# Another order of statements in an attention and mixture-of-experts kernel on eight cores

**Profiler page.** How to read it: one execution, slowest core, us unless ns; L and a number is a source line. 1 busy time by engine, 2 the same in 40 slices (tenths; PEclk the granted TensorE clock), 3 DMA queues, 4 the chain that set the end, 5 groups by cost and what they waited for, 6 DMA issues and landing times.

```text
span 107.5 us, 2606 instructions; the slowest of 8 cores (105.9 to 107.5 us)
## 1 busy us (share of the span) xinstructions
PE 99.8 (93%) x817; PEld 90.1 (84%) x817; DVE 75.8 (71%) x304; ACT 61.6 (57%) x165; POOL 42.2 (39%) x90
## 2 busy tenths in 40 slices
PE   6899999659989999999999999999999999999970
PEld 6898389545549997999999959999999999999950
DVE  5697999992498883796583767779739596267382
ACT  4065396858737898728348531836446654936440
POOL 8411300740940307985004844630877710540000
PEclk9999999955799999999999999999999999999998
DMA  2889999400000000000000000000000100010002
GB/s 61 213 224 239 321 302 332 188 6 3 0 0 6 0 0 0 6 0 0 3 0 6 3 0 0 0 0 6 0 3 0 54 4 0 0 49 0 6 33 65
DMA packets 2477, 5.73 MB, mean 53 GB/s; under 512 B 352, under 2 KB 1440, under 8 KB 2208
## 3 DMA queue, kind: packets, MB, share of 16 engines
q1 hardware_dynamic: 2464, 5.57, 17.3%
HBM read 5.05 MB, written 0.52 MB: 52 GB/s over the span
## 4 chain that ended last, share of the span: by engine, by line
PE 80%; DVE 10%; issue 3%; POOL 3%; ACT 1%; POOLq 0%; ACTq 0%
PE pb L1797 24%; PE pb L1781 7%; PE pb L1782 6%; PE pb L1783 6%; PE pa L1632 4%; PE pb L1621 3%; PE pa L1692 3%; PE pb L1716 2%; PE pa L1647 2%; PE pa L1758 2%; DVE xbd L1345 2%; PE pa L1706 2%; POOL hrs L457 2%; PE pa L1675 1%; PE pb L1586 1%
## 5 line engine op out<-in xcount | busy, mean ns | idle before, releaser
L746 ACT ACTIVATE hT<-pb,prm 128x256 f32<-128x256 f32 x64 | 27.6, 472 | 21.1 <-PE pb L1783 11.5
L1797 PE MATMUL pb<-w2s,hT 128*128 128x128 f32 x252 | 32.5, 275 | 0.0
L1797 PEld LDWEIGHTS pb<-w2s,hT 128*128 128x128 f32 x252 | 30.3, 191 | 0.0
L1288 DVE SCALAR_TENSOR_TENSOR acc<-pb,wr,acc 128x128 f32<-128x128 f32 x55 | 16.7, 345 | 6.5 <-PE pb L1797 6.3
L1781 PE MATMUL pb<-xnh,w1l 128*128 128x256 f32 x64 | 21.1, 330 | 0.0
L1783 PE MATMUL pb<-xnh,w1h 128*128 128x256 f32 x64 | 17.9, 280 | 0.0
L1782 PE MATMUL pb<-xnl,w1h 128*128 128x256 f32 x64 | 17.9, 280 | 0.0
L1781 PEld LDWEIGHTS pb<-xnh,w1l 128*128 128x128 f32 x64 | 12.1, 189 | 0.6 <-issue 0.2
L1782 PEld LDWEIGHTS pb<-xnl,w1h 128*128 128x128 f32 x64 | 12.2, 190 | 0.0
L1783 PEld LDWEIGHTS pb<-xnh,w1h 128*128 128x128 f32 x64 | 12.0, 188 | 0.0
L505 POOL TENSOR_TENSOR w1l<-w1f,w1h 128x256 fp32r<-128x256 f32 x8 | 6.1, 779 | 10.1 <-ACT w1h L702 10.1
(11 more groups left out here) (218 smaller groups left out, 204.6 us busy)
## 6 DMA issues: line engine op xcount, KB each, us to landing
w1f<-in_w SPq DMA_DIRECT2D x1, 1024.0 KB, 10.5
w2s<-in_w SPq DMA_DIRECT2D x1, 1024.0 KB, 14.9
vbd<-in_ctx_v SPq DMA_DIRECT2D x1, 792.0 KB, 13.9
xs<-in_x SPq DMA_DIRECT2D x1, 384.0 KB, 4.1
gmat<-in_gens SPq DMA_DIRECT2D x1, 384.0 KB, 5.6
cT<-in_ctx_t SPq DMA_DIRECT2D x1, 384.0 KB, 8.1
out<-res SPq DMA_DIRECT2D x3, 128.0 KB, 1.7
prm<-in_params SPq DMA_DIRECT2D x1, 287.0 KB, 10.6
```

Source lines behind the costliest of these rows:

```text
L746: a.activation(hT[:, e % 2, f, :], pb[:, f, 0:T], ACT.Gelu, bias=b1[:, HF * e + f:HF * e + f + 1]).then_inc(s_h, 1)
L1288: ins = v.scalar_tensor_tensor(out=acc[:, par, c, :], in0=product, scalar=weight, in1=acc[:, par, c, :], op0=ALU.mult, op1=ALU.add)
L1797: ins = m.matmul(output_bank(t, e, c), hT[:, e % 2, f, P * c:P * c + P], w2s[:, HF * e + f, :], start=(f == 0), stop=(f == HF - 1))
```

**Old kernel.**

- time, median of 3 runs: 110.02 us (109.98 to 110.94)
- profiled execution: 109.37 us, span of the slowest core 107.5 us
- spans of the 8 cores: 105.9 to 107.5 us
- busy, of the span: PE 93%, DVE 71%, ACT 57%, POOL 39%
- PE clock: full, but two or three slices of 2.7 us from about 21 us on at half
- chain that ended last: PE 80%, DVE 10%, issue 3%, POOL 3%

**Task.**

```
x = x + mlstm(layernorm(x), ctx, ctx, ...)      # x: 128 x 64 x 128, 4 heads of 32
    gates = [q, k, v] @ (ig, fg) + bias;  log_D = cumsum(log_sigmoid(f)) differences + i, causal
    C = (q k^T / sqrt(32)) * exp(log_D - max);  h = C / max(|sum C|, exp(-max)) @ v
    head norm of h, times outnorm_weight
x = x + ffn(layernorm(x), ...)
    xn = layernorm(x) * gamma + beta
    abel = gelu(xn @ abel_w + abel_b)
    w = softmax of the 2 largest of xn @ moe_gate_w + b, of 8 experts
    moe = sum_e w_e * (gelu(xn @ ew1_e + eb1_e) @ ew2_e + eb2_e)        # 128 -> 256 -> 128
    moe = moe @ expm(gens0) @ expm(gens1) @ expm(gens2)
    gate = sigmoid([abel, moe] @ gc_w + gc_b);  residual + abel * (1 - gate) + moe * gate
```

**Modification.** The order of steps on all four computing engines changes. Besides, the two copies of the normalised input, one statement before, are two (norm_t writes xn, norm_high writes xnh), with a semaphore each; the two zeroed halves of xbd have a semaphore each; a few waits are added where the order no longer implies them. The number of warm_up products stays as it was. Cut to its core:

```diff
 # ScalarE: the two copies
             def norm_t(u):
...
-                for dest in (xnh, xn):
-                    ins = a.activation(dest[:, u % 2, :], pa[:, 0, 0:T], ACT.Identity, bias=lnb[:, 0:1],
-                                       scale=lng[:, 0:1])
-                ins.then_inc(s_xn, 1)
+                a.activation(xn[:, u % 2, :], pa[:, 0, 0:T], ACT.Identity, bias=lnb[:, 0:1], scale=lng[:, 0:1]
+                             ).then_inc(s_xn, 1)
+
+            def norm_high(u):
+                act.wait_ge(s_params, 16)
+                act.wait_ge(s_yT_ps, u + 1)
+                after(act, s_h_ps, HF * E * (u - 1))
+                a.activation(xnh[:, u % 2, :], pa[:, 0, 0:T], ACT.Identity, bias=lnb[:, 0:1], scale=lng[:, 0:1]
+                             ).then_inc(s_xnh, 1)
...
 # VectorE
             start_rows()
-            empty_heads()
             query_stats(0)
-            gate_weights()
             query_moments(0)
             query_variance(0)
-            query_norm(0)
             folded()
             pair_picks(1)
+            query_norm(0)
+            head_picks(0)
+            gate_weights()
             pair_picks(0)
             tile_picks(0)
+            empty_heads()
+            chunk_picks(0)
+            query_stats(2)
+            gate_bias(0)
...
-            series_term(2, 2)
             square_sums(0)
-            least_variance(0)
             head_variance(0)
-            series_term(1, 2)
+            gate_bias(1)
             head_scale(0)
-            gate_bias(1)
...
             decay_rows(1)
+            series_term(2, 2)
+            series_term(1, 2)
+            series_term(1, 3)
+            series_term(2, 3)
+            series_term(0, 2)
             logits_out(0)
             first_peak(0)
             first_keys(0)
             first_rank(0)
             first_hot(0)
-            norm_low(0)
-            series_term(1, 3)
-            series_term(2, 3)
-            decayed(1)
             exp_join(1)
             other_logits(0)
+            second_peak(0)
+            second_keys(0)
+            second_rank(0)
+            norm_low(0)
+            decayed(1)
+            series_term(0, 3)
+            exp_join(0)
...
 # TensorE
             gates(0)
             warm_up(2)
             gates_t(0)
+            warm_up(2)
+            scores(0)
+            each(exp_powers)
             causal(0)
-            warm_up(2)
-            each(exp_powers)
-            scores(0)
             exponents(0)
             transposes(1)
-            least_normalizer(0)
             transposes(2)
             warm_up(1)
             warm_up(1)
-            transposes(3)
-            values(0)
+            least_normalizer(0)
             gates(1)
             warm_up(1)
+            values(0)
+            transposes(3)
             gates(2)
             warm_up(2)
             gates(3)
...
             exponents(1)
+            exponents(2)
             logits(0)
-            exponents(2)
-            scores(1)
+            each(exp_join, 1)
             causal(3)
             exponents(3)
-            each(exp_join, 1)
-            values(1)
+            scores(1)
+            each(exp_join, 0)
             hidden(0, 0, 0)
             hidden(0, 0, 1)
-            each(exp_join, 0)
+            values(1)
             hidden(0, 1, 0)
             hidden(0, 1, 1)
```

More of the change, by code:

```diff
@@ L542, in empty_heads @@
             def empty_heads():
-                g.memset(xbd[:, TILES // 2:TILES], 0.0).then_inc(s_zeros, 1)
+                g.memset(xbd[:, TILES // 2:TILES], 0.0).then_inc(s_zeros[1], 1)
             def empty_rows():
@@ L547, in empty_rows @@
                 g.memset(b2r[:, :, :], 0.0).then_inc(s_empty_rows, 1)
+            empty_gates(0)
+            half_root()
+            empty_heads()
+            query_rstd_first()
+            empty_gates(1)
             scan_rows()
-            empty_gates(0)
+            fixed_beta(0)
             empty_mask()
-            empty_heads()
-            half_root()
-            query_rstd_first()
-            fixed_beta(0)
+            fixed_beta(1)
             fixed_delta(0)
-            fixed_beta(1)
-            empty_gates(1)
+            fixed_delta(1)
             weights_low(0)
-            empty_rows()
+            base_scale(0)
             weights_low(1)
-            fixed_delta(1)
             weights_low(2)
@@ L573, in _ @@
             residual(1)
-            weights_low(6)
+            norm_rstd(1)
+            abel_sum(0)
+            base_scale(1)
             weights_low(7)
-            norm_rstd(1)
-            base_scale(1)
-            base_sum(1)
             gate_abel(0)
             norm_low(1)
+            base_sum(1)
             expert_shares(1)
@@ L780, in _ @@
             softplus(0)
-            gate_rows_of(0)
+            causal_mask()
             query_log()
             query_rstd_later()
+            gate_rows_of(0)
             decay(0)
+            transposed(1)
+            transposed(2)
+            query_heads(1, 0)
+            exp_transposed(0)
             least_normalizer(0)
-            transposed(1)
-            query_heads(1, 0)
+            transposed(3)
+            exp_power(0)
+            head_squares(0)
             query_heads(1, 1)
             query_heads(1, 2)
[L790 to L793, removed]
             head_log(0)
             head_rstd(0)
-            query_heads(1, 3)
+            gate_size(1)
+            gate_exp(1)
+            softplus(1)
             weights_high(0)
@@ L799, in _ @@
             weights_high(2)
[L800 to L803, removed]
             norm_log(0)
             norm_rstd(0)
+            gate_rows_of(1)
+            gate_rows_of(2)
+            least_normalizer(1)
             exp_power(1)
-            gate_rows_of(1)
-            least_normalizer(1)
-            gate_rows_of(2)
+            gate_rows_of(3)
+            query_heads(1, 3)
+            exp_transposed(1)
             norm_t(0)
+            query_heads(2, 0)
+            decay(1)
+            decay(2)
+            norm_high(0)
             weights_high(3)
             weights_high(4)
+            query_heads(2, 1)
             weights_high(5)
[L814 to L817, removed]
             decay(3)
@@ L820, in _ @@
             gelu(0, 0, 1)
+            gelu(0, 1, 0)
+            gelu(0, 1, 1)
+            query_heads(2, 2)
+            weights_high(6)
+            query_heads(2, 3)
             gelu_abel(0)
+            route(0)
             head_squares(1)
[L823 to L827, removed]
             gelu(0, 2, 0)
             gelu(0, 2, 1)
-            query_heads(2, 2)
-            query_heads(2, 3)
+            gelu(0, 3, 0)
+            square_transposed(0)
             query_heads(3, 0)
-            query_heads(3, 1)
-            gelu(0, 3, 0)
             gelu(0, 3, 1)
             gelu(0, 4, 0)
[L837 to L842, removed]
             gelu(0, 4, 1)
             gelu(0, 5, 0)
+            query_heads(3, 1)
+            weights_high(7)
+            query_heads(3, 2)
+            square_transposed(1)
             gelu(0, 5, 1)
-            square_transposed(1)
+            query_heads(3, 3)
             norm_t(1)
+            weights_t(0)
+            norm_high(1)
+            gelu_abel(1)
             gelu(0, 6, 0)
@@ L868, in _ @@
             gelu(1, 4, 1)
+            norm_t(2)
             gelu(1, 5, 0)
@@ L892, in _ @@
             gelu(2, 5, 1)
+            mix_gate(0)
+            norm_high(3)
+            gelu(2, 6, 0)
+            gelu(2, 6, 1)
             gelu_abel(2)
             norm_t(3)
-            gelu(2, 6, 0)
-            gelu(2, 6, 1)
             gelu(2, 7, 0)
@@ L1344, in empty_heads @@
             def empty_heads():
-                v.memset(xbd[:, 0:TILES // 2], 0.0).then_inc(s_zeros, 1)
+                v.memset(xbd[:, 0:TILES // 2], 0.0).then_inc(s_zeros[0], 1)
             start_rows()
-            empty_heads()
             query_stats(0)
-            gate_weights()
             query_moments(0)
             query_variance(0)
-            query_norm(0)
             folded()
             pair_picks(1)
+            query_norm(0)
+            head_picks(0)
+            gate_weights()
             pair_picks(0)
             tile_picks(0)
+            empty_heads()
+            chunk_picks(0)
+            query_stats(2)
+            gate_bias(0)
+            tile_picks(1)
+            query_stats(3)
             head_picks(1)
-            query_stats(2)
+            query_moments(2)
             query_stats(1)
+            query_moments(3)
             query_moments(1)
[L1362 to L1368, removed]
+            query_variance(1)
             log_gates(0)
@@ L1379, in _ @@
             query_norm(3)
+            least_rows(0)
+            series_term(1, 1)
+            series_term(2, 1)
             decayed(0)
+            series_term(0, 1)
+            negative_sums(0)
+            largest_sums(0)
+            head_sums(0)
```

(187 more changed lines are left out.)

105 lines of the change are left out of this document (51 added, 54 removed).

**Predicted.** The prediction took TensorE to bound the kernel from about 33 us to 102 us; an earlier first hidden product gave 110.02 - 1.2 = 108.8 us, with a range of 107.3 to 110.6 us.

**After the run.** Slower: a run takes 1.9% more time than it did.

The new order made the kernel slower: 112.28 us (median, 112.13 to 112.51) against 110.48 us for the old kernel in the same series, a ratio of 1.0187 with a 95% interval of 1.0129 to 1.0246. The forecast was 108.8 us. Times are medians of all executions of one series, while a ratio compares the executions of the two kernels in the same series and leaves out those in which cores of one die ran longer at a lower granted clock, so a ratio does not follow from two times of different series.

What follows compares the result with a forecast made beforehand.

Steps and rivals of the forecast that it cites:

- TensorE bounds the kernel from the first hidden product on: From about 33 us to 102 us TensorE has no idle time, so a first hidden product 1.2 us earlier is handed on.
- The series terms go into VectorE's idle 3.28 us: Before the logits, five series terms fill VectorE's idle stretch, so TensorE's join can follow the logits at about 28.3 us.
- the saving of 1.2 us: At the first hidden product on TensorE: start near 31.9 us in place of 33.12 us.
- The memset of the zeroed tile: At the start, moving VectorE's memset of xbd delays gate_bias(0) and tile 0's heads about half a microsecond, mostly filled by TensorE.
- The clock is worth little: Over the whole kernel, granted clock hardly matters: the core at 0.983 took 106.1 us, one at 0.960 took 105.9 us.
- The strongest way to a slower kernel: The 1.76 us memset delays first exponents and gates of tiles 1 to 3, giving 110.6 us; slower by over 1%: 0.12.

**Why the prediction was wrong.**

**The main cause.** The new order packs VectorE between 26 and 35 us and lets GpSimd compute w1l, the low part of the expert weights, beside it; where both run, VectorE's instructions are stretched, and they were the path to the first hidden product. From the gates of tiles 1 to 3 to that product VectorE's operations took 3.3 us longer than the shortest of their form, against 0.9 us in the old kernel. With w1l cut to 8 of 256 columns in the new kernel, and the zeroing of the rest put where ScalarE was idle, the first hidden product came at 31.98 us instead of 34.31 us and the time fell from 112.28 to 110.46 us. In the profiled executions the last sums came 2.4 us earlier. So about 2.3 us of the new kernel's way to that product is collision. On the chain of waits of the new kernel's slowest core the stretched instructions lost 2.9 us against their length in the cut kernel. The clock does not make the difference: the cut kernel's profiled cores had more of it (0.964 to 0.991), but over all executions its cores above 0.975 took 107.0 us in the median and those of the new kernel 109.45, and the cores below 107.8 and 109.7 us. Single cores that had half the clock at nearly the same times show how the loss varies: 35.04 us for the first hidden product against 32.21 on one, 33.60 against 33.06 on another. The old kernel was not run with this cut; some of its 0.9 us would fall too, so the cut kernel's ratio of 1.006 sets a new order without collision against an old one with it.

In the old kernel two of the w1l subtractions ran while VectorE stood idle, and cost it nothing; in the new one the same two ran beside the keys. The rows of the old kernel's slowest core, with its first join on TensorE:

```profile
22.09 0.81 DVE L1018 TENSOR_TENSOR_SCAN cum<-ones,lf 128x64 f32<-128x64 f32 x1
...
26.68 1.42 POOL L505 TENSOR_TENSOR w1l<-w1f,w1h 128x256 fp32r<-128x256 f32 x2 [3.93 <-ACT w1h L702]
...
31.67 0.91 PE L1675 MATMUL pa<-poly,um 128*128 128x128 f32 x6 [0.39 <-issue]
```

The same join on core 0 of that execution had no idle time ahead of it:

```profile
30.23 0.91 PE L1675 MATMUL pa<-poly,um 128*128 128x128 f32 x6
```

Point by point:

- *TensorE bounds the kernel from the first hidden product on, so an earlier one is handed on whole.* Right in kind: what came later there came later at the end, and in the cut kernel earlier. But the stretch behind was not untouched, it grew from 69.5 to 70.6 us (old: 32.08 to 101.62; new: 34.31 to 104.87), and stayed at 70.5 us in the cut kernel. Where these 1.0 us come from is open: with the old order kept for all that stands behind the gates of tiles 1 to 3 the stretch was 69.5 us, but with the new order up to the hidden products of the first two experts and the old one behind them it was 71.1 us.
- *The series terms go into VectorE's idle 3.28 us, the logits follow at 28.3 us and the first hidden product starts near 31.9 us, 1.2 us saved.* This is the step that failed, and twice. First, the sum had no term for what GpSimd does beside these instructions. Five series terms took 3.57 us beside w1l and 2.67 us without; the two key instructions 1.34 and 0.37 us; the masking of the first choice 0.75 and 0.17 us. Second, the saving of 1.2 us was read from one core, the slowest one, on which TensorE had half the clock until 28.1 us, VectorE idled 3.28 us and the first join waited 0.39 us for the series terms. On the other seven cores VectorE idled 1.74 to 2.28 us and TensorE had no wait ahead of that join, so there was hardly a wait to save. The first hidden product stood at 32.08 us in the median of the cores, and with w1l cut in the new kernel it came at 31.98 us: the clock time that was forecast, but 0.1 us saved and not 1.2. The logits were even later (28.64 us in the median, 27.70 in the old kernel), since the gates came 0.45 us later and TensorE now has exponents(2) ahead of them (this second reason is read from the orders and was not tested). The old kernel had collisions too: on seven cores most of its 0.9 us is one scan (0.81 us for 0.29), which stood ahead of the idle time, and on the slowest core on the chain of waits.
- *The memset of the zeroed tile, moved behind tile_picks(0), costs about half a microsecond, and TensorE mostly fills it.* The size was right, the second half not: with the memset alone put back in the new kernel the first gates came 0.5 us earlier, and so did the first hidden product and the end of the trace.
- *The clock is worth little.* The loss does not come from it: the cores' mean granted clock was 0.967 in the median after (0.963 to 0.969) and 0.963 before (0.960 to 0.984). As a price it was put too low: over six executions of the old kernel, the cores above 0.975 took 106.1 us in the median and the others 106.9, a difference of 0.8 us.
- *The strongest way to a slower kernel was the memset, with 110.6 us.* A slower kernel was given a chance of 0.12, and the mechanism was another: the memset cost 0.5 us, and 110.6 us was still 1.7 us below the measured time.

One thing was not foreseen and makes the runs with parts of the change hard to read: parts of the order can't be judged alone. The new start in the old kernel cost 1.95% (1.04 to 2.87), start and middle together 1.98% (1.38 to 2.58), the whole 1.87% (1.29 to 2.46), and VectorE's middle order alone 3.7% (2.8 to 4.5), the last because TensorE's old order then waited 2.5 us for a step that VectorE did late. Putting the one wait that ended last (xnl) earlier in the new kernel moved the first hidden product by 1.0 us, but not the hidden products of the third expert (38.70 for 38.67 us). And putting ScalarE's first three high copies back ahead of the gates left the first hidden product at 34.58 us, and 2.8 of the 3.3 us of stretching. Which move, if any single one, brings w1l onto VectorE's path is open; that the overlap costs is shown.

The Trainium skill, in SBUF — State Buffer, section "Who interferes with whom", has a mechanism for this: VectorE and GpSimd share a pair of ports, it is taken as an exclusive lock, and a VectorE instruction with two inputs in SBUF contends with a GpSimd instruction that reads SBUF, but a reduction does not. The traces agree: the keys (0.36 and 1.34 us) and the series terms have two such inputs, and GpSimd's subtraction reads SBUF; the reductions kk and m ran beside w1l 39 times in the traces with the whole w1l, and none took over 0.17 us (the shortest 0.15). Two inputs are not the only way to it: the instruction that writes vv has one tensor as input, and took 0.63 us beside w1l and 0.16 us without.

**What to carry to other kernels.**

Before an idle stretch of VectorE is filled, look at what GpSimd does in it: an idle engine can be the room in which the other's work costs nothing, and an instruction's price is its duration beside what it will run beside. A stretched instruction shows in the profile as busy time and not as a wait; compare the durations of one form (same line, same shape) within a trace to find it. And an order is tuned as a whole: move a step on one engine only together with the steps of the others that wait for it, and expect no sum from halves put back. Last, read a saving from all cores: the wait that is to be removed may stand on the slowest core alone.

**What the runs showed of the hardware.**

The stretching goes both ways and depends on the kind of instruction and on which engine starts first. GpSimd's w1l took 0.72 us alone, and two of them took 2.25 us beside VectorE's series terms in the new kernel; those took up to 0.99 us each in place of 0.53 (1.98 us for two in the chain, 2.67 for five in the cut kernel). Zeroing did not collide: in the old kernel both engines zeroed their half of xbd at the same time, from 1.36 us on, VectorE in 1.76 us and GpSimd in 1.80 us,

```profile
1.37 1.80 POOL L543 MEMSET xbd<- 128x2048 f32 x1
```

and in the new kernel, each by itself, they took the same 1.76 and 1.80 us. The Trainium skill, on the same page and in the section "SBUF: two separate sides", says that whichever engine starts first has the pair for its whole instruction while the other blocks; a 128x8 instruction that takes 0.21 to 0.27 us alone and 0.66 or 0.76 us beside subtractions of 0.7 us is what that would look like. The traces bear it out by the order of starts: in all 40 cases in which VectorE's er product (0.69 us) started first and a w1l subtraction beside it, er kept its length and the subtraction took 1.24 to 1.25 us in place of 0.72; in the 34 cases in which the subtraction started ahead of the masking of the first choice, the masking took up to 0.75 us in place of 0.16, and the subtraction 0.73 us in the median.
